# Mamba scan: two batches of state, B and C stacked on the two partition halves, and their K=64 products issued as pairs on half-array tiles

## The edit

The two banks of partitions now hold two batches: batches 0 and 1 on partitions 0 to 63, batches 2 and 3 on 64 to 127. Products that contract over 64 partitions, or that have 64 output partitions, are issued alternately for the two halves. The decay rows of a chunk are copied by DMA onto both halves (`rc`). B's transposes are two of 128x128, and go to bank B instead of bank D; `from_state` therefore waits for ScalarE's copy out of that bank (`bt`). C x B is written to banks C and D, and the new state to bank B alone. `decay(1)` no longer sits between `from_chunk` and `states`, and `turn_b` comes after `turn_back`.

```diff
-                ("acc", ...), ("xs", ...), ("bs", [DS, B, CH]), ("cs", [DS, B, CH]), ...
-                ("bt", ...), ("state", [DS, B, DI]), ("stmp", [DS, B, DI]), ...
+                ("acc", ...), ("xs", ...), ("bs", [P, H2, CH]), ("cs", [P, H2, CH]), ...
+                ("bt", ...), ("state", [P, H2, DI]), ("stmp", [P, H2, DI]), ...
+            t["rc"] = s.sb(f"rc{d}", [P, CH], F32R)
...
+                        t["sig"]["lmm"].before(sp, it, 2)
+                        hold(sp, passed_sp)
+                        for side in range(2):
+                            sp.dma_start(t["rc"][HALF * side:HALF * (side + 1)].bitcast(F32),
+                                         st["rows"][:, bass.ds(it * CH, CH)].bitcast(F32)).then_inc(t["sig"]["rin"].sem, 16)
...
                 def decayed_state(it, d, t, S):
-                    S["st"].before(pool, it, 2)
+                    S["st"].before(pool, it, 1)
                     pool.tensor_tensor(t["stmp"][:].rearrange("p b (h e) -> p (b h) e", h=NH),
                                        t["state"][:].rearrange("p b (h e) -> p (b h) e", h=NH),
-                                       st["etot"][0:DS, d, it, :].unsqueeze(2).broadcast_to((DS, B * NH, HD)),
+                                       st["etot"][:, d, it, :].unsqueeze(2).broadcast_to((P, H2 * NH, HD)),
                                        ALU.mult).then_inc(S["stmp"].sem, 1)
...
-                        free, cnt = (("st", 1), ("st", 2), ("yta", 1))[k]
+                        free, cnt = (("st", 1), ("y", 2), ("yta", 1))[k]
...
-                def decay(it, d, t, S, b):
-
-                    if b < 2:
-                        S["evac"].now(pe, it, (2, 4)[b])
-                    else:
-                        S["lexp"].now(pe, it, NH * (b - 1))
-                    bank = t["BA"[b % 2]]
-                    pe.matmul(bank[:], identb[:], cmb[:], start=True, stop=False, skip_group_check=True)
+                def decay(it, d, t, S, pair):
+
+                    S["rin"].now(pe, it, 32)
+                    for side in range(2):
+                        if pair == 0:
+                            S["evac"].now(pe, it, (2, 4)[side])
+                        else:
+                            S["lexp"].now(pe, it, NH * (side + 1))
+                        pe.matmul(t["BA"[side]][:], identb[:], cmb[:], start=True, stop=False, skip_group_check=True)
                     for h in range(NH):
-                        n = b * NH + h
-                        n += d * B * NH
-                        mm = pe.matmul(bank[:, h * P:(h + 1) * P], pick[:, n:n + 1].broadcast_to((4 * B * NH, P)),
-                                       st["rows"][:, bass.ds(it * CH, CH)] if not isinstance(it, int) else
-                                       st["rows"][:, it * CH:(it + 1) * CH], start=False, stop=(h == NH - 1), skip_group_check=True)
+                        for side in range(2):
+                            n = d * B * NH + (2 * pair + side) * NH + h
+                            rows = slice(HALF * side, HALF * (side + 1))
+                            mm = pe.matmul(t["BA"[side]][:, h * P:(h + 1) * P], pick[rows, n:n + 1].broadcast_to((HALF, P)),
+                                           t["rc"][rows], start=False, stop=(h == NH - 1),
+                                           skip_group_check=True)
                     mm.then_inc(S["lmm"].sem, 1)
 
                 def b_times_c(it, d, t, S):
-                    S["silu"].now(pe, it, 4)
+                    S["silu"].now(pe, it, 6)
                     S["evac"].now(pe, it, 6)
-                    for b in range(B):
-                        mm = pe.matmul(t["C"][:, b * P:(b + 1) * P], t["bs"][:, b, :], t["cs"][:, b, :], start=True,
-                                       stop=True, skip_group_check=True)
-                    mm.then_inc(S["gmm"].sem, 1)
-
-                def turn_b(it, d, t, S):
-
-                    S["silu"].now(pe, it, 3)
                     S["zs"].now(pe, it, 2)
                     hold(pe, passed_pe)
-                    for b in range(B):
-                        mm = pe.transpose(t["D"][:, b * DS:(b + 1) * DS], t["bs"][:, b, :], ident[0:DS, 0:DS])
+                    for j in range(H2):
+                        for k in range(2):
+                            rows = slice(DS * k, DS * (k + 1))
+                            mm = pe.matmul(t["CD"[k]][:, j * P:(j + 1) * P], t["bs"][rows, j, :], t["cs"][rows, j, :],
+                                           start=True, stop=True, skip_group_check=True)
+                    mm.then_inc(S["gmm"].sem, 1)
+
+                def turn_b(it, d, t, S):
+
+                    S["xd"].now(pe, it, 1)
+                    for j in range(H2):
+                        mm = pe.transpose(t["B"][:, j * P:(j + 1) * P], t["bs"][:, j, :], ident[:])
                     mm.then_inc(S["btmm"].sem, 1)
...
-                def from_state(it, d, t, S, k):
-
-                    S["st"].before(pe, it, 2)
-                    S["xd"].now(pe, it, k + 1)
-                    for j in range(2):
-                        mm = pe.matmul(t["BA"[k]][:, j * DI:(j + 1) * DI], t["cs"][:, 2 * k + j, :],
-                                       t["state"][:, 2 * k + j, :], start=True, stop=True, skip_group_check=True)
+                def from_state(it, d, t, S):
+
+                    S["st"].before(pe, it, 1)
+                    S["xd"].now(pe, it, 2)
+                    S["bt"].now(pe, it, 1)
+                    for j in range(H2):
+                        for k in range(2):
+                            rows = slice(DS * k, DS * (k + 1))
+                            mm = pe.matmul(t["BA"[k]][:, j * DI:(j + 1) * DI], t["cs"][rows, j, :], t["state"][rows, j, :],
+                                           start=True, stop=True, skip_group_check=True)
                     mm.then_inc(S["yomm"].sem, 1)
 
                 def from_chunk(it, d, t, S, k):
 
                     S["w"].now(pe, it, 4)
-                    if k == 1:
-                        S["bt"].now(pe, it, 1)
...
-                def states(it, d, t, S, k):
-                    S["y"].now(pe, it, k + 1)
-                    S["xdd"].now(pe, it, k + 1)
-                    for j in range(2):
-                        b = 2 * k + j
-                        mm = pe.matmul(t["BA"[k]][0:DS, j * DI:(j + 1) * DI], t["bt"][:, b, :],
-                                       t["xdd"][:, b].rearrange("p h e -> p (h e)"), start=True, stop=True,
-                                       skip_group_check=True)
+                def states(it, d, t, S):
+
+                    S["y"].now(pe, it, 1)
+                    S["xdd"].now(pe, it, 2)
+                    for j in range(H2):
+                        for k in range(2):
+                            b = H2 * k + j
+                            mm = pe.matmul(t["B"][DS * k:DS * (k + 1), j * DI:(j + 1) * DI], t["bt"][:, b, :],
+                                           t["xdd"][:, b].rearrange("p h e -> p (h e)"), start=True, stop=True,
+                                           skip_group_check=True)
                     mm.then_inc(S["stmm"].sem, 1)
...
                     if front:
                         run(decay, front, 0)
                     if back:
-                        run(from_state, back, 0)
+                        run(from_state, back)
                     if front:
                         run(gate, front, 0)
                     if back:
-                        run(from_state, back, 1)
                         run(from_chunk, back, 0)
                         run(from_chunk, back, 1)
-                    if front:
-                        run(decay, front, 1)
                     if back:
-                        run(states, back, 0)
-                        run(states, back, 1)
+                        run(states, back)
                     if front:
                         run(gate, front, 1)
-                        run(decay, front, 2)
-                        run(decay, front, 3)
+                        run(decay, front, 1)
...
                         run(b_times_c, front)
-                        run(turn_b, front)
                     if back:
                         run(turn_back, back, 0)
                         run(turn_back, back, 1)
+                    if front:
+                        run(turn_b, front)
...
                 def b_tokens(it, d, t, S):
                     S["btmm"].now(act, it, 1)
-                    S["stmm"].before(act, it, 2)
-                    act.activation(flat(t["bt"][:]), t["D"][:, 0:B * DS], ACT.Copy).then_inc(S["bt"].sem, 1)
+                    S["stmm"].before(act, it, 1)
+                    act.activation(t["bt"][:].rearrange("p (k j) n -> p j k n", j=H2),
+                                   t["B"][:, 0:B * DS].rearrange("p (j k n) -> p j k n", j=H2, k=2), ACT.Copy
+                                   ).then_inc(S["bt"].sem, 1)
...
+                    else:
+
```

(107 more changed lines are left out.)

## The computation

```python
def _mamba3(x, in_proj, conv_w, conv_b, A_log, dt_bias, D, norm_w, out_proj):
    zxbcdt = x @ in_proj
    z, xbc, dt = jnp.split(zxbcdt, [D_INNER, D_INNER + CONV_DIM], axis=-1)
    ...
    conv = sum((xp[:, i:i + l, :] * conv_w[:, i] for i in range(K))) + conv_b
    xbc = jax.nn.silu(conv)
    xh, Bm, Cm = jnp.split(xbc, [D_INNER, D_INNER + D_STATE], axis=-1)
    ...
    y = _ssd(xh, dt, A, Bm, Cm) + xh * D[None, None, :, None]
    yg = y.reshape(b, l, D_INNER) * jax.nn.silu(z)
    yn = yg * jax.lax.rsqrt(jnp.mean(yg * yg, -1, keepdims=True) + EPS) * norm_w
    return yn @ out_proj

# inside _ssd, by chunks of the sequence:
Lmat = jnp.exp(_segsum(dAc.transpose(0, 1, 3, 2)))
Y_diag = jnp.einsum('bcln,bcsn,bchls,bcshp->bclhp', Cc, Bc, Lmat, xc)
decay_st = jnp.exp(Acs[:, :, -1:, :] - Acs)
states = jnp.einsum('bcln,bclh,bclhp->bchpn', Bc, decay_st, xc)
def step(carry, inp):
    st, dec = inp
    new = st + carry * dec[:, :, None, None]
    return (new, carry)
...
Y_off = jnp.einsum('bcln,bchpn,bclh->bclhp', Cc, prev, jnp.exp(Acs))
```

## The kernel as it stood

| what | value |
|---|---|
| time, median of 3 runs | 5156.85 us (5150.98 to 5222.49) |
| profiled execution, its own time | 5137.72 us |
| its span in the trace | 5135.1 us |
| mean granted TensorE clock | 0.899 |
| TensorE matmul busy | 4459.1 us, 87% of the span |
| TensorE weight load busy | 3146.7 us, 61% |
| VectorE busy | 2818.7 us, 55% |
| ScalarE busy | 2335.1 us, 45% |
| GpSimd busy | 1057.4 us, 21% |

### One profiled run, no edit

The page is one execution under the profiler, slowest core; times in us unless marked ns, Lnnn a source line. Parts: engine busy times, 40 slices in busy tenths (PEclk is TensorE's granted clock), DMA queues, the critical chain, the costliest instruction groups (busy, mean ns, idle before and its releaser), DMA issues. The chain is left out here.

```text
span 5135.1 us, 111450 instructions
## 1 busy us (share of the span) xinstructions
PE 4459.1 (87%) x41980; PEld 3146.7 (61%) x41980; DVE 2818.7 (55%) x4166; ACT 2335.1 (45%) x5018; POOL 1057.4 (21%) x902
## 2 busy tenths in 40 slices
PE   7999967888866799999999997524999999999979
PEld 6777722222225577777777775122878787878865
DVE  2111065666421588888888886521655555555534
ACT  1111013554652477777777775401544444444420
POOL 2110012102000455555555552010000000000000
PEclk9999967998986899999999998757898989898979
DMA  1000011111122100000000002768333333233368
GB/s 51 29 33 16 11 41 54 34 43 45 50 99 109 29 25 25 20 25 25 25 20 25 25 22 108 287 115 221 75 88 77 89 76 89 73 90 77 86 139 235
DMA packets 340428, 359.85 MB, mean 70 GB/s; under 512 B 160048, under 2 KB 287152, under 8 KB 326128
## 3 DMA queue, kind: packets, MB, share of 16 engines
q1 hardware_dynamic: 280592, 232.56, 16.6%
q0 software_dynamic: 12480, 55.32, 4.4%
q10 hardware_dynamic: 47040, 67.12, 3.5%
HBM read 214.84 MB, written 139.98 MB: 69 GB/s over the span
## 5 line engine op out<-in xcount | busy, mean ns | idle before, releaser
L2154 DVE COPY cv_gm<-cv_pf 128x512 f32<-128x512 f32 x1024 | 663.9, 686 | 414.4 <-PE cv_pf L2074 413.9
L2190 ACT ACTIVATE cv_gm<-cv_pf 128x512 f32<-128x512 f32 x1024 | 561.8, 597 | 501.8 <-PE cv_pf L2074 501.5
L2074 PE MATMUL cv_pf<-cv_ph,st_mt 64*128 64x128 f32 x8192 | 613.9, 293 | 40.6 <-issue 40.4
L2074 PEld LDWEIGHTS cv_pf<-cv_ph,st_mt 64*128 64x128 f32 x8192 | 541.1, 202 | 156.3 <-issue 88.4
L2095 PE MATMUL cv_py<-cv_gm,cv_ux 128*32 128x128 f32 x16384 | 607.9, 291 | 17.7 <-issue 16.1
L1460 DVE SCALAR_TENSOR_TENSOR mm_acc<-mm_raw,mm_cw,mm_acc 128x512 f32<-128x512 f32 x576 | 488.3, 883 | 97.3 <-ACT mm_acc L1361 92.5
L2095 PEld LDWEIGHTS cv_py<-cv_gm,cv_ux 128*32 128x32 f32 x16384 | 450.1, 116 | 69.1 <-issue 26.4
L714 ACT ACTIVATE att_e<-att_sc 128x512 f32<-128x512 f32 (+1 forms) x576 | 303.8, 559 | 330.4 <-PE att_sc L601 181.4
L794 DVE TENSOR_REDUCE att_mp<-att_pu 128x1 f32<-128x512 f32 (+2 forms) x576 | 344.6, 640 | 166.4 <-PE att_pu L688 120.8
L2035 POOL DMA_DIRECT2D y_prod<-cv_yp x64 | 56.8, 887 | 1453.1 <-DVE cv_yp L2162 1453.1
L688 PE MATMUL att_pu<-att_ks,att_qs 128*128 128x512 bf16 (+2 forms) x576 | 236.1, 423 | 65.7 <-DVE att_mp L794 55.1
(11 more groups left out here) (263 smaller groups left out, 8088.5 us busy)
## 6 DMA issues: line engine op xcount, KB each, us to landing
y_prod<-cv_yp POOLq DMA_DIRECT2D x64, 512.0 KB, 4.1
cv_yr<-y_prod SPq DMA_DIRECT2D x256, 128.0 KB, 3.2
ln_x<-t SPq DMA_DIRECT2D x16, 1024.0 KB, 4.8
hn<-ln_y ACTq DMA_DIRECT2D x16, 1024.0 KB, 4.8
mm_xin<-hn SPq DMA_DIRECT2D x64, 256.0 KB, 3.1
u<-dft_uo SPq DMA_DIRECT2D x16, 1024.0 KB, 4.6
cv_u<-u SPq DMA_DIRECT2D x128, 128.0 KB, 2.9
z_hat<-cv_zo SPq DMA_DIRECT2D x64, 256.0 KB, 3.5
```

Source lines behind the costliest of these rows:

```text
L2074: mm = pe.matmul(pf[:, n % 2, r, x * P:(x + 1) * P], mt[rows, par, half, 4 * n + x, :], ph[rows, k, par * P:(par + 1) * P], start=True, st ...
L2154: copy(gm[:, unit % 2, :, e0:e0 + 4], pf[:, n % 2, side].rearrange("p (x n) -> p n x", x=4)).then_inc(ready, 1)
L2190: evicting(act, lambda dst, src: act.activation(dst, src, ACT.Copy), 0)
```

## Forecast, written ahead of the run

The prediction took TensorE to bound the scan (busy 196.38 of 200 us). Per half, 3.5 us saved less 2.0 us idle left 1.5 us, over 64 halves 96 us: from 5157 to 5060 us, range 4990 to 5130.

## Timing with the edit

The edit cost 1.3% of the run time.

| kernel | time, median | runs |
|---|---|---|
| before | 5158.19 us | 20 (5136.15 to 5222.49) |
| changed | 5232.55 us | 20 (5180.18 to 5273.47) |

The changed kernel takes 1.0126 times the time of the one before (95% interval 1.0103 to 1.015): a small, clear loss of about 65 us (0.0126 x 5158). The ratio is that of the mean times without three runs in a slower state (one of the kernel before, two of the changed one), so it differs a little from the quotient of the two medians.

The account below looks back on a forecast made before the run.

Parts of the forecast that it names:

- TensorE work saved by the pairs: Decay rows 1.3, from-state 1.1, new state 1.1, C x B 0.6: 4.1 us a half, taken as 3.5 for pipeline tails.
- Pairs overlap, from the 75 ns a matmul of a spectral product: Scan matmuls on half arrays overlap like the alternating spectral product: 75 ns a matmul, against about 165 for a decay row.
- The copy of B comes about 2.0 us too late: From-state waits for ScalarE's copy of B, last in its list; TensorE idles about 2.0 us in every half.
- 3.5 saved, 2.0 lost, so 1.5 us remain: Per half of the scan, saving less wait leaves 1.5 us; over 64 halves a gain of 96 us.
- nearly the limit: VectorE, with 18.9 us of work per half, loses only one state addition and would come close to being the limit.
- The way to end on the other side: Pairs in the scan do not overlap, only the 2.0 us wait is left: near 5280 us; slower by over 2% got 0.05.

## Afterwards

### Why the prediction was wrong

The forecast was a gain of 96 us (5060 us); measured was a loss of about 65 us. **The main cause of the loss is that from-state now waits for ScalarE's copy of B, which ScalarE makes last in its list: TensorE idles 2.1 us in every half of the scan and in most halves then runs for 3 to 4 us at half clock.** With that copy made earlier in ScalarE's list, and nothing else altered, the changed kernel took 0.973 of the time before (0.969 to 0.978) in place of 1.013.

Per half of the pipeline (64 in the scan) the account, in us, is:

| term | forecast | measured | from |
|---|---|---|---|
| TensorE work saved by the pairs | -3.5 | -3.2 | busy 196.38 of 200 us in halves of 22.35 us is 21.95 us; 187.30 of 200 in halves of 20.02 us is 18.74 us with the early copy and the two sides queued one behind the other |
| idle for the copy of B | +2.0 | +2.1 | 135.4 us before from-state over 64 halves |
| other idle time of TensorE | 0 | +0.9 | 22.35 - 21.95 = 0.40 us before, 20.02 - 18.74 = 1.28 us in the same version |
| half clock after the idle time | 0 | +1.3 | mean half 23.34 us, 22.02 us where the idle time was filled |
| sum | -1.5 | +1.1 | halves of 22.35 and 23.34 us in the middle of the scan: +0.99 |

The first and the third row are read from the version whose trace has all its matmul records. The version with the early copy alone took 19.93 us a half; its trace, which lacks about two records a half, would give -3.65 and +1.2. The sum of the two rows is the same to 0.1 us either way.

*Pairs overlap, from the 75 ns a matmul of a spectral product.* Right, and near in size (3.2 for 3.5 us). The products of the two sides, that is of the lower and the upper half of the array, start 0.01 us apart. (The number of matmuls, said to stay, fell by two a half, as B is turned in two pieces for four: 41852 weight loads for 41980.) With a full-array product put between the sides of from-state and new state, in the version with the early copy, the half went from 19.93 to 22.42 us, and TensorE's busy time in it from 18.30 to 20.57 us. The Trainium skill says the same in "TensorEngine Tiling (Array Packing)", section "Tiling Modes": tiles work independently and can load weights and multiply in parallel. The trace agrees, with those 0.01 us.

*The copy of B comes about 2.0 us too late.* Right: 2.10 us.

*3.5 saved, 2.0 lost, so 1.5 us remain.* This is the step that failed. It kept the price of every other stage at the durations of a trace in which TensorE idled 1.8% of the scan at a clock of 1.00. Two terms were missing.

The larger one (1.3 us a half): after 2.1 us of idle time the granted clock dropped from 1.00 to 0.50 (2.4 to 1.2 GHz), and the gate's six matmuls took 1.65 us, not 0.98. Ten of the 61 halves in the middle of the scan kept the clock through the same wait and took 22.0 us, the others 23.6 us. When eight unused matmuls kept TensorE busy while it waited, none of those 61 halves lost its clock, all took about 22.0 us, and the kernel took 0.995 of the time before (0.992 to 0.998). So the clock alone turned a small gain into a loss. The Trainium skill, "TensorE: Matmul & The Clock Gate", section "Part 1: The HAM clock gate (the "warmup" mystery)", states that the array's clock has a half rate and a full rate and that idleness brings the half rate. The trace agrees on both levels, 0.50 and 1.00, and the fall went when the idle time was filled.

The smaller one (0.9 us a half): TensorE was the limit before and is so less once its work shrinks. With the early copy much of its idle time is spread over waits of 0.3 to 0.4 us each, in 900 us of the scan among others for VectorE's gate (16.4 us, 45 times), the decay exponentials (15.8 us, 45 times) and the norm (12.9 us, 46 times). In the same stretch of the kernel before, none of these three waits is listed. The forecast named VectorE (18.9 us of work a half) as nearly the limit, and then charged nothing for it; with the early copy VectorE was busy 180.95 of 200 us.

*The way to end on the other side: pairs that do not overlap, so that only the wait is left, 5280 us.* The loss came about in another way, with pairs that overlap. And the price given for the wait alone was far too low: the kernel before with only the wait added took 5938 us (one run), since its clock stayed at 0.50 for some 20 us of each half.

### What to carry to other kernels

When a change makes an engine's work shorter and also moves a result into a shared bank, look up who empties that bank and where the emptying stands in its engine's list; here one copy moved forward in a list was worth 4 points (1.013 to 0.973). Price an idle gap of TensorE with the clock behind it, not only with its own length, and where a gap can't be avoided, try filling it with other matmuls (1.013 to 0.995 here). The products on the two half arrays overlapped here whenever nothing on the full array stood between them, so keep other stages out from between the sides.

### What the runs showed of the hardware that was not expected

- The time at half clock isn't set by the idle gap alone. A gap of 2.1 to 2.2 us was followed by 3 to 4 us at 0.50 in the changed kernel, and sometimes by none. The halves without a fall come regularly, one after every five or six with a fall: in six halves in a row (from-state from 2256.70 us on) the clock fell 0.24, 0.50, 0.86, 1.13, 1.45 and 1.68 us after from-state had begun, and in the next not at all. All these halves do the same work after nearly the same wait, so neither sets which of them is spared. What does isn't shown. A gap of 2.34 us in the kernel before with the added wait was followed by some 20 us at 0.50, though TensorE was then busy 3.50 of 3.50 us and 4.00 of 4.00 us. What brings the clock back wasn't tested.
- Matmuls for the two half arrays need not alternate in the program. With two to four for the lower half queued ahead of those for the upper half, the products of from-state ran interleaved, 0.01 to 0.06 us apart, and a half took 20.01 us against 19.93. With a product on the full array between them they ran one after the other (22.42 us a half).
